# Count stage: who issues the stores of the planes, and when x and the root weights are loaded

## Chip, cores and metric

The kernel runs on one core of a Trainium2 chip. The metric is the device time of one execution in microseconds (us). The engines are TensorE (PE), VectorE (DVE), ScalarE (ACT), GpSimd (POOL) and SyncE (SP). SP does no arithmetic here: it only issues transfers. ACT can issue transfers too, between its own instructions. Transfers that SP issues run in DMA queue q1, those of ACT in q10.

## The reference

The model adds four blocks to x (1250 nodes by 768): a relational graph convolution (RGCN), a mixture of experts, a two-layer graph attention and an attention layer. The changed stage prepares the graph: from 40,000 edges (src, dst, type 0 to 7) it counts how many edges of each type go from each node to each other. The convolution then uses these counts:

```python
def _rgcn_conv(x, src, dst, etype, W, root, b):
    x_src = x[src]
    seg = dst * num_rel + etype
    sums = jax.ops.segment_sum(x_src, seg, num_segments=num_nodes * num_rel)
    cnt = jax.ops.segment_sum(jnp.ones((src.shape[0],), dtype=x.dtype), seg, num_segments=num_nodes * num_rel)
    mean = sums / jnp.maximum(cnt, 1.0)[:, None]
    mean = mean.reshape(num_nodes, num_rel, -1)
    out = jnp.einsum('nri,rio->no', mean, W)
    return out + x @ root + b
...
edge_index = jnp.stack([src, dst])
x = x + _L0_gnn_ref(_layernorm(x, axis=-1), edge_index, edge_type_8, L0_gnn_W1, L0_gnn_root1, ...)
x = x + _L0_ffn_ref(_layernorm(x, axis=-1)[None], ...)[0]
x = x + _L1_gnn_ref(_layernorm(x, axis=-1), edge_index, ...)
x = x + _L1_ffn_ref(_layernorm(x, axis=-1)[None], ...)[0]
```

## The kernel before

The count stage is `adjacency_phase`. The edges lie sorted by destination in DRAM (`edge_records`). The stage walks over 160 **blocks** of 8 destination nodes (`SMALL_BLOCKS`, `SMALL`). 16 blocks make a **round** of 128 destinations (`PER`; 10 rounds, numbered q from 0), 8 blocks make a **batch** (`BATCH`; 20 batches, numbered k from 0).

- **SP** loads the records of block b (L348) into `rec`, which holds two batches. It may load batch k once DVE has begun batch k - 2 (`batch_made`, k - 1). At block 16 it also issues the load of the root weights `w_raw` (L345, 2304 KB), at block 32 the two loads of the rows of x (L337 and L340, 3456 KB and 294 KB). Both go into q1 ahead of the records that follow.
- **DVE** waits for all 8 records of a batch (`rec_in`), subtracts a base (L385, `own`), and makes 3 chunks for every block: two one-hot tiles each (L394, L395). It may be at most 12 chunks, that is 4 blocks, ahead of PE (`HOT`, `products`). After batch 4 it takes the largest root weight (L401, `most`), after batch 7 it works out a scale (L405), after batch 10 it makes `w_lo` (L410).
- **PE** multiplies the tiles (L475, L476) into one of three PSUM sets: the counts of block b. Between blocks it works on the finished round before: at blocks 2 to 11 of a round it sums the degrees (L425), at blocks 2, 4 and 6 the planes in three thirds (L439), at 9, 11 and 13 it transposes the sums (L454).
- **ACT** copies the counts of each block from PSUM into `stage` (L545, two instructions), which holds two rounds. Between blocks i = 0 to 15 of a round it works off the round before in `after(q, i)`: at i = 0 to 7 it issues the store of plane i (L513, 320 KB in runs of 256 bytes); at 3, 5, 7 `keep` copies a third of the sums into `stage_all` (L493), on which PE waits before the next third; at 8 it issues the store of `stage_all` (L519); at 10, 12, 14 it makes the mask (L501) and at 14 issues its store (L505, `no_edge`). In `share_root` it issues at block 46 the write of `most` to DRAM (L527, `largest`: 128 partitions of 4 bytes), waits for it at block 49 (`most_out`) and reads it back as a row (L530); at blocks 68 to 73 it makes `w_hi`.
- Before ACT overwrites a half of `stage`, it waits for the 8 stores of round q - 2 (`stored`). A `keep` of its first third waits for the store of `stage_all` two rounds back (`all_out`).

After block 159 PE and ACT work off round 9 alone, with nothing beside it: the **tail**. The stage ends when all stores have landed; then the next phase (layer norm, L759 and following) starts behind a barrier.

## Time and profile before

| | |
|---|---|
| time, median of 3 runs | 4773.24 us (4770.1 to 4776.22) |
| the profiled execution | 4777.61 us, span 4776.0 us |
| PE busy | 4104.7 us (86%) |
| DVE busy | 2328.1 us (49%) |
| ACT busy | 1154.0 us (24%) |
| count stage in the trace | first block on DVE at 68.74 us, last ACT store issued at 363.55 us, next phase at 377.13 us |

The span is the time from the first to the last instruction in the trace; the profiled execution was 1.6 us longer than its span. Names such as `adj_acc` are the buffer names of the count stage with `adj_` ahead. "ACTq" and "SPq" rows are transfers being issued by that engine's instruction queue. "x8" is the number of instructions merged in a row.

### The profile page before, as it was taken

How to read it: one execution, taken by the hardware profiler on the slowest of the kernel's cores; microseconds unless marked ns; L12 is line 12 of the kernel's file. 1: busy time of each engine (PE TensorE's matmuls, PEld its weight loads, DVE VectorE, ACT ScalarE, POOL GpSimd, SP SyncE). 2: the span in 40 equal slices, each digit the busy share in tenths (PEclk: the TensorE clock that was granted, in tenths of full speed). 3: DMA queues.
4: the chain of work that ended last, by engine and by line, in shares of the span. 5: the costliest groups of instructions: out<-in, count | busy, mean ns of one | idle time of the engine just before them, and what ended most of it. 6: DMA issues, size and time to landing. Idle time of an engine off the chain costs nothing. (4 is left out here: it accounts for less than half of the span.)

```text
span 4776.0 us, 69972 instructions
## 1 busy us (share of the span) xinstructions
PE 4104.7 (86%) x26985; PEld 2731.2 (57%) x26985; DVE 2328.1 (49%) x4428; ACT 1154.0 (24%) x2197; POOL 256.5 (5%) x252
## 2 busy tenths in 40 slices
PE   3995999999994999999997996889378748879998
PEld 1663555555552555555554884458145437767777
DVE  7985333333335333333334444567723753357774
ACT  5551111111111111111111221224212301137772
POOL 0000000000000000000000000000200120012220
PEclk9997999999996999999998998999689859989999
DMA  3771112121211121111111102435232213233222
GB/s 99 137 159 53 53 52 53 53 53 53 53 43 63 47 53 54 52 52 53 53 33 37 40 20 91 139 114 162 84 108 71 84 69 112 93 72 85 68 46 89
DMA packets 323498, 347.43 MB, mean 73 GB/s; under 512 B 176755, under 2 KB 265787, under 8 KB 323054
## 3 DMA queue, kind: packets, MB, share of 16 engines
q1 hardware_dynamic: 187470, 251.53, 18.6%
q10 hardware_dynamic: 125584, 41.09, 4.0%
q0 software_dynamic: 10128, 50.35, 3.1%
q8 instruction: 229, 3.75, 0.3%
q14 instruction: 87, 0.71, 0.1%
HBM read 265.39 MB, written 77.37 MB: 72 GB/s over the span
## 5 line engine op out<-in xcount | busy, mean ns | idle before, releaser
L1018 PE MATMUL rgcn_sums<-rgcn_counts,x_part 128*128 128x512 f16 (+1 forms) x5760 | 1022.3, 339 | 5.1 <-issue 5.1
L1018 PEld LDWEIGHTS rgcn_sums<-rgcn_counts,x_part 128*128 128x128 f16 x5760 | 560.9, 98 | 458.4 <-issue 7.4
L990 PE MATMUL rgcn_prod<-w_hi,rgcn_m_hi 128*128 128x384 f16 x2160 | 705.4, 327 | 17.6 <-DVE rows L1093 17.6
L990 PE MATMUL rgcn_prod<-w_lo,rgcn_m_hi 128*128 128x384 f16 x2160 | 705.4, 327 | 0.0
L990 PE MATMUL rgcn_prod<-w_hi,rgcn_m_lo 128*128 128x384 f16 x2160 | 705.2, 326 | 0.0
L1048 ACT ACTIVATE rgcn_m_hi<-rgcn_mean 128x512 f16<-128x512 f32 (+1 forms) x324 | 173.0, 551 | 1724.1 <-DVE rgcn_mean L1082 1631.6
L1093 DVE SCALAR_TENSOR_TENSOR rows<-rgcn_prod,rgcn_unscale,rows 128x384 f32<-128x384 f32 x360 | 221.8, 617 | 567.3 <-PE rgcn_prod L990 567.2
L1082 DVE TENSOR_TENSOR rgcn_mean<-rgcn_sums,rgcn_inv 128x512 f32<-128x512 f32 (+1 forms) x288 | 161.0, 587 | 670.2 <-PE rgcn_sums L1018 660.2
L990 PEld LDWEIGHTS rgcn_prod<-w_hi,rgcn_m_hi 128*128 128x128 f16 x2160 | 211.7, 98 | 159.6 <-DVE rows L1093 19.2
L990 PEld LDWEIGHTS rgcn_prod<-w_hi,rgcn_m_lo 128*128 128x128 f16 x2160 | 211.7, 98 | 140.3 <-issue 1.0
L990 PEld LDWEIGHTS rgcn_prod<-w_lo,rgcn_m_hi 128*128 128x128 f16 x2160 | 211.6, 98 | 140.3 <-issue 0.8
L3100 ACT ACTIVATE attn_e<-attn_banks 128x384 f32<-128x384 f32 (+1 forms) x360 | 191.1, 531 | 133.5 <-PE attn_banks L3033 133.5
L3131 DVE TENSOR_REDUCE attn_least<-attn_banks 128x1 f32<-128x1250 f32 x120 | 174.9, 1457 | 80.4 <-PE attn_banks L3013 80.4
L3092 ACT ACTIVATE attn_p_hi<-attn_e 128x384 f16<-128x384 f32 (+1 forms) x360 | 203.3, 565 | 0.0
L1068 DVE TENSOR_TENSOR rgcn_m_lo<-rgcn_mean,rgcn_m_hi 128x512 f16<-128x512 f32 (+1 forms) x324 | 190.9, 589 | 25.0 <-ACT rgcn_m_hi L1048 11.4
L2359 PE MATMUL agg_banks<-gat_xl,agg_weight 128*128 128x258 f32 x800 | 176.4, 384 | 15.4 <-DVE agg_weight L2322 15.4
L2023 PE MATMUL proj_prod<-proj_w_hi,gat_g 128*128 128x384 f16 x640 | 158.2, 329 | 32.3 <-DVE proj_w_lo L2106 32.3
L395 DVE TENSOR_SCALAR adj_hot_key<-adj_ids,adj_own 128x640 f16<-128x640 f16 x480 | 181.6, 378 | 0.0
L2359 PEld LDWEIGHTS agg_banks<-gat_xl,agg_weight 128*128 128x128 f32 x800 | 152.9, 192 | 39.0 <-DVE agg_weight L2322 15.9
L2023 PE MATMUL proj_prod<-proj_w_hi,gat_f 128*128 128x512 f16 x480 | 144.0, 381 | 34.0 <-DVE proj_w_lo L2106 34.0
L3155 DVE TENSOR_TENSOR attn_p_lo<-attn_e,attn_p_hi 128x512 f16<-128x512 f32 (+2 forms) x240 | 142.2, 596 | 36.3 <-ACT attn_p_hi L3092 35.0
L3011 PE MATMUL attn_banks<-attn_k_twice,attn_q_both 128*128 128x512 f32 x360 | 139.4, 387 | 23.2 <-DMA attn_k_ones<-attn_qk 13.0
(424 smaller groups left out, 6822.7 us busy)
## 6 DMA issues: line engine op xcount, KB each, us to landing
rgcn_counts<-edge_counts SPq DMA_DIRECT2D x320, 128.0 KB, 2.1
w_raw<-L_gnn_W POOLq DMA_DIRECT2D x16, 2304.0 KB, 9.4
edge_counts<-adj_stage ACTq DMA_DIRECT2D x80, 320.0 KB, 4.0
agg_counts<-all_counts SPq DMA_DIRECT2D x80, 320.0 KB, 3.0
proj_none<-no_edge SPq DMA_DIRECT2D x20, 640.0 KB, 4.8
experts_raw<-L_ffn_W SPq DMA_DIRECT2D x8, 1152.0 KB, 5.9
rgcn_counts<-edge_counts SPq DMA_DIRECT2D x160, 56.5 KB, 1.8
rgcn_inv<-inverse_degrees POOLq DMA_DIRECT2D x32, 256.0 KB, 3.4
```

The costliest lines, as they stand in the source:

```text
L395: v.tensor_scalar(hot_key[:, n % HOT, :], ids[:, :], mine[:, 1:2], None, ALU.is_equal)\
L990: last = pe.matmul(prod[h][:, 0:HD], a[k][:, f, at], b[w_k][:, f, half(h)], start=f == 0 and b is w_hi and a is m_hi, stop=f == KB - 1 and ...
L1018: last = pe.matmul(sums[f][:, 0:width(c)], part[:, s, f * P:(f + 1) * P], counts[:, s % CS, 0:width(c)], start=s == 0 and part is x_hi, st ...
L1048: act.activation(m_hi[k][:, f, 0:width(c)], mean[:, f % 2, 0:width(c)], ACT.Copy)\
L1068: v.tensor_tensor(m_lo[k][:, f, 0:width(c)], mean[:, f % 2, 0:width(c)], m_hi[k][:, f, 0:width(c)], ALU.subtract).then_inc(m_lo_made, 1)
L1082: last = v.tensor_tensor(mean[:, f % 2, 0:width(c)], sums[f][:, 0:width(c)], inv[:, inv_row, 0:width(c)], ALU.mult)
L1093: v.scalar_tensor_tensor(out=out[:, t, half(h)], in0=prod[h][:, 0:HD], scalar=unscale[w_k][:, 0:1], in1=out[:, t, half(h)], op0=ALU.mult, ...
L2023: last = pe.matmul(prod[i % 4][:, 0:w], f[a][:, kb, t * P:(t + 1) * P], w_parts[b][j % 2][:, kb, 0:w], start=kb == 0 and (a, b) == (0, 0), ...
L2359: last = pe.matmul(banks[:, bank(g, k), 0:c + 2], weight[:, n % RING, k * P:(k + 1) * P], xl[:, s, at_head(h)], start=s == 0, stop=s == S - 1)
L3092: act.activation(p_hi[n % RING][0:m, 0:nt * P], e[n % ERING][0:m, 0:nt * P], ACT.Copy).then_inc(hi_s, 1)
L3100: act.activation(e[n % ERING][0:m, 0:nt * P], turned[n % 3][0:m, 0:nt * P], ACT.Exp, scale=HC ** -0.5).then_inc(exp_s, 1)
L3131: v.tensor_reduce(least[:, h % 2, t:t + 1], banks[:, bank:bank + 3, :].rearrange("p b c -> p (b c)")[:, 0:N], AXX, ALU.max, negate=True).t ...
```

## The change

The eight stores of the planes and the store of `stage_all` are taken out of ACT's `after` and given to SP. SP issues them in `store(q, i)`, one after each record load from block 32 on: store (q, i) of round q = b // 16 - 2 stands behind the load of block b. The first store of a round waits until the whole round is staged; the store of `stage_all` moves from i = 8 to i = 9 and waits for the three `keep`. The stores of the last two rounds follow behind the last record load. The loads of x move from block 32 to block 16, the root weights from 16 to 32. So the users of the root weights move by two batches: `most` to batch 6, the scale to batch 9, `w_lo` to batch 12; on ACT the write of `largest` from block 46 to 62, the wait for it from 49 to 70, `w_hi` from 68 to 84. ACT still issues the mask, `largest` and the inverse degrees.

```diff
--- before.py
+++ after.py
@@ -331,9 +331,20 @@
             @block.sync
             def _(sp):
                 def run():
+                    def store(q, i):
+                        to = slice(q * P, (q + 1) * P)
+                        if i == 0:
+                            sp.wait_ge(staged, (q + 1) * PER * 2)
+                        if i < R:
+                            sp.dma_start(c_dram[plane(i, 0)].rearrange("(m p) d -> p m d", p=P)[:, :, to],
+                                         stage[:, q % 2, :, i, :]).then_inc(stored[q % 2], 16)
+                        if i == R + 1:
+                            sp.wait_ge(kept, (q + 1) * len(THIRDS))
+                            sp.dma_start(ctot_dram.rearrange("(m p) d -> p m d", p=P)[:, :, to],
+                                         stage_all[:, q % 2, :, :]).then_inc(all_out[q % 2], 16)
                     for b in range(SMALL_BLOCKS):
                         k = b // BATCH
-                        if b == 4 * BATCH:
+                        if b == 2 * BATCH:
                             sp.dma_start(rows[:, 0:NT - 1, :], x[0:(NT - 1) * P, :].rearrange("(t p) d -> p t d", p=P))\
                                 .then_inc(x_in, 16)
                             sp.wait_ge(cleared, 1)
@@ -341,13 +352,18 @@
                         if k >= 2:
 
                             sp.wait_ge(batch_made, k - 1)
-                        if b == 2 * BATCH:
+                        if b == 4 * BATCH:
                             sp.dma_start(w_raw[:, :, :], root.rearrange("(k p) n -> p k n", p=P)).then_inc(root_in, 16)
                         sp.nop(nofuse=True)
                         start = sp.value_load(starts[0:1, b:b + 1], min_val=0, max_val=E)
                         sp.dma_start(rec[:, b % (2 * BATCH), :, :].rearrange("p a b -> p (a b)"),
                                      edge_dram[bass.ds(start * 4, SMALL_GROUP * 4)].rearrange("(p n) -> p n", p=P))\
                             .then_inc(rec_in[k % 2], 16)
+                        if b >= 2 * PER:
+                            store(b // PER - 2, b % PER)
+                    for q in range(rounds - 2, rounds):
+                        for i in range(PER):
+                            store(q, i)
                     sp.wait_ge(x_in, 32)
                 where_flag(sp, flag, run, False)
 
@@ -396,16 +412,16 @@
                                 .then_inc(hot_made, 1)
                         if k % 2 == 1 and k >= 3:
                             invert(k // 2 - 1)
-                        if k == 4:
+                        if k == 6:
                             v.wait_ge(root_in, 16)
                             v.tensor_reduce(most[:, :], w_raw[:, :, :].rearrange("p k n -> p (k n)"), AXX, ALU.max,
                                             apply_absolute_value=True).then_inc(most_made, 1)
-                        if k == 7:
+                        if k == 9:
                             v.wait_ge(most_in, 16)
                             v.tensor_reduce(top[:, :], most_row[:, :], AXX, ALU.max).then_inc(scaling, 1)
                             v.wait_ge(scaling, 1)
                             power_below(v, scaling, 1, top[:, :], powers[:, 0:1], scale[:, :])
-                        if k == 10:
+                        if k == 12:
                             v.wait_ge(w_hi_made, KB)
                             v.scalar_tensor_tensor(out=w_lo[0][:, :, :], in0=w_raw[:, :, :], scalar=scale[:, 0:1],
                                                    in1=w_hi[0][:, :, :], op0=ALU.mult, op1=ALU.subtract)
@@ -506,31 +522,21 @@
                                 .then_inc(none_out[q % 2], 16)
 
                     def after(q, i):
-                        to = slice(q * P, (q + 1) * P)
-                        if i == 0:
-                            act.wait_ge(staged, (q + 1) * PER * 2)
-                        if i < R:
-                            act.dma_start(c_dram[plane(i, 0)].rearrange("(m p) d -> p m d", p=P)[:, :, to],
-                                          stage[:, q % 2, :, i, :]).then_inc(stored[q % 2], 16)
                         if i in (3, 5, 7):
                             keep(q, (i - 3) // 2)
-                        if i == R:
-                            act.wait_ge(kept, (q + 1) * len(THIRDS))
-                            act.dma_start(ctot_dram.rearrange("(m p) d -> p m d", p=P)[:, :, to],
-                                          stage_all[:, q % 2, :, :]).then_inc(all_out[q % 2], 16)
                         if i in (10, 12, 14):
                             turned_back(q, (i - 10) // 2)
                     def share_root(b):
 
-                        if b == 46:
+                        if b == 62:
                             act.wait_ge(most_made, 1)
                             act.dma_start(most_dram.rearrange("(p o) -> p o", o=1), most[:, :]).then_inc(most_out, 16)
-                        if b == 49:
+                        if b == 70:
                             act.wait_ge(most_out, 16)
                             act.dma_start(most_row[:, :], most_dram.partition_broadcast(P)).then_inc(most_in, 16)
-                        if 68 <= b < 68 + KB:
+                        if 84 <= b < 84 + KB:
                             act.wait_ge(scaling, 5)
-                            act.activation(w_hi[0][:, b - 68, :], w_raw[:, b - 68, :], ACT.Copy, scale=scale[:, 0:1])\
+                            act.activation(w_hi[0][:, b - 84, :], w_raw[:, b - 84, :], ACT.Copy, scale=scale[:, 0:1])\
                                 .then_inc(w_hi_made, 1)
                     for b in range(SMALL_BLOCKS):
                         q, k, at = b // PER, b // PER % 2, slice(b % PER * SMALL, (b % PER + 1) * SMALL)
```

## Rows read from the trace of the kernel before

**Rows 1.** Windows by engine: us, busy (x), clock, DMA share, GB/s
```profile
180.00:200.00 20.00, 19.38 (x208) 13.99 (x207) 19.72 (x85) 13.18 (x32) 0.00 (x0) 1.00 0.61 135
```

**Rows 2.** ScalarE timeline: start, us, line; store of `stage_all`, every round
```profile
141.64 0.38 ACTq L519 DMA_DIRECT2D all_counts<-adj_stage_all  x1
...
176.83 0.38 ACTq L519 DMA_DIRECT2D all_counts<-adj_stage_all  x1
...
229.21 0.38 ACTq L519 DMA_DIRECT2D all_counts<-adj_stage_all  x1
...
256.74 0.38 ACTq L519 DMA_DIRECT2D all_counts<-adj_stage_all  x1
```

**Rows 3.** ScalarE timeline of an undisturbed round
```profile
213.68 0.34 ACTq L505 DMA_DIRECT2D no_edge<-adj_none_turned  x1
...
223.94 0.38 ACTq L513 DMA_DIRECT2D edge_counts<-adj_stage  x1
...
225.39 0.44 ACT L545 ACTIVATE adj_stage<-adj_acc 128x320 f16<-128x320 f32 x1 [0.21 <-PE adj_acc L476]
```

**Rows 4.** ScalarE timeline while x is loaded
```profile
104.32 5.68 ACTq L513 DMA_DIRECT2D edge_counts<-adj_stage  x1
...
110.04 0.60 ACT L493 ACTIVATE adj_stage_all<-adj_turned 128x512 f32<-128x512 f32 x1 [4.96 <-issue]
...
115.46 0.38 ACTq L519 DMA_DIRECT2D all_counts<-adj_stage_all  x1
```

**Rows 5.** DMA queues, window 100 to 104 us: packets, MB, share
```profile
q1 hardware_dynamic: 483, 1.48, 91.6%
q10 hardware_dynamic: 480, 0.12, 13.3%
```

**Rows 6.** ScalarE timeline around block 49
```profile
152.67 0.51 ACTq L527 DMA_DIRECT2D largest<-adj_most  x1
...
163.39 0.44 ACT L545 ACTIVATE adj_stage<-adj_acc 128x320 f16<-128x320 f32 x1 [8.08 <-DMA largest<-adj_most]
```

**Rows 7.** Source view of L1035, a like transfer later, x17: landing time
```profile
DMA to landing us min/median/max: 7.8/8.5/9.6
```

**Rows 8.** ScalarE timeline, end of the stage
```profile
347.18 4.22 ACTq L513 DMA_DIRECT2D edge_counts<-adj_stage  x4
...
355.34 2.81 ACTq L513 DMA_DIRECT2D edge_counts<-adj_stage  x2
...
363.16 0.35 ACTq L505 DMA_DIRECT2D no_edge<-adj_none_turned  x1
```

**Rows 9.** TensorE timeline, end of the stage; idle before in brackets
```profile
352.17 1.96 PE L439 MATMUL adj_turned<-adj_stage,ident_h 128*128 128x128 f16 x32 [1.48 <-ACT adj_stage_all L493]
...
355.98 1.07 PE L439 MATMUL adj_turned<-adj_stage,ident_h 128*128 128x128 f16 x16 [0.86 <-ACT adj_stage_all L493]
```

**Rows 10.** SyncE timeline: start, us, line, transfers
```profile
76.50 0.43 SPq L345 DMA_DIRECT2D w_raw<-L_gnn_root  x1
77.68 18.24 SPq L348 DMA_DIRECT2D adj_rec<-edge_records  x16
95.97 0.86 SPq L337 DMA_DIRECT2D rows<-x  x1
...
99.80 213.53 SPq L348 DMA_DIRECT2D adj_rec<-edge_records  x128
```

**Rows 11.** VectorE timeline: batches 2, 3 and 4 begin; the `w_lo` operation
```profile
91.28 0.22 DVE L385 TENSOR_TENSOR adj_own<-adj_rec,adj_base 128x72 f32<-128x72 f32 x1
...
102.55 0.22 DVE L385 TENSOR_TENSOR adj_own<-adj_rec,adj_base 128x72 f32<-128x72 f32 x1
...
122.33 0.16 DVE L385 TENSOR_TENSOR adj_own<-adj_rec,adj_base 128x72 f32<-128x72 f32 x1
...
221.12 5.01 DVE L410 SCALAR_TENSOR_TENSOR w_lo<-w_raw,adj_scale,w_hi 128x4608 f16<-128x4608 f32 x1
```

**Rows 12.** DMA issues, 0 to 460 us: KB, median us to landing
```profile
adj_rec<-edge_records SPq DMA_DIRECT2D x160, 6.0 KB, 2.0
```

## Prediction

> **What bounds the kernel now.** I read the page first: PE is busy 86% of the span, so I looked for the places where it is not. The change touches the count stage alone, from 69 us to the barrier ahead of 377 us, so the rest of the kernel is taken as moved in one piece. The windows view, in stretches of 20 us, shows what sets the pace of the stage: in an undisturbed stretch PE is busy 19.38 of 20 us [rows 1]. ACT is not the bound there (13.18 of 20).
>
> Second view: the ScalarE timeline. One instruction stands once in each round, the store of `stage_all`; the distance of two of them is the length of a round [rows 2]. From 176.83 to 229.21 are two rounds, 26.2 us each. From 141.64 to 176.83 it is 35.19 us, which is 9.0 too many. From 229.21 to 256.74 it is 27.53 us, 1.3 too many. The other rounds look like the regular ones. So an expected gain must come from three places: the round with 9.0 us too many, the first round with work beside it, and the tail. What happens in each:
>
> - **While x is loaded.** The store of plane 5 keeps ACT's issuer for 5.68 us; ACT stands idle for 4.96 us ahead of the `keep` that PE needs [rows 4]. In an undisturbed round the same store takes 0.38 us [rows 3]. From this store to the store of `stage_all` it takes 115.46 - 104.32 = 11.1 us against 229.21 - 223.94 = 5.3 us [rows 2 to 4]. This is 5.9 us lost. The reason is in the queues [rows 5]: while x flows, q1 and q10 pass 483 and 480 packets in 4 us, one for one, and since one of x is large, ACT's stores get 0.12 MB of 1.60.
> - **Block 49.** ACT waits 8.08 us until `largest` has landed: issued at 152.67, ACT goes on at 163.39, so it took up to 10.7 us [rows 6]. The same kind of transfer takes 7.8 to 9.6 us in 17 later cases [rows 7], so it is slow by itself. Blocks 46 to 49 leave it too little time.
> - **Tail.** The 8 stores of round 9 are issued from 347.18 to 358.15 us, 1.4 us each [rows 8], and the `keep` stand between them. PE waits 1.48 and 0.86 us for two `keep` [rows 9].
>
> **The change part by part.**
>
> 1. *Stores leave ACT, undisturbed rounds: 0.* A store takes 0.38 us to issue [rows 3], and ACT issues it while its own arithmetic of that block still runs; after it ACT waits for PE anyway. If that cover were missing it would be 9 x 0.38 = 3.4 us a round, but PE at 19.38 of 20 [rows 1] leaves no room for it. So 26.2 us a round stay.
>
> 2. *x at block 16: +5.9 us gained.* x then flows before the first store exists (block 16 is the first at which round 0 is whole). x is issued at 76.5 instead of the root weights. From Rows 5, 1.48 MB in 4 us, its 3.84 MB take 10.4 us: until about 89. The records of batch 2 stand behind it in q1. SP issues them from 76.5 + 3.8 (the distance from x to the next record, 95.97 to 99.80) = 80.3, at 18.24/16 = 1.14 us each [rows 10]: the last at 88.3, landed 2.0 us later [rows 12], at 90.3. DVE wants them at 91.28 [rows 11]. Cost taken 0. Bounds: 0 and 1.3 us, if they come at the 1.3 us each that SP needed in the stretch behind x; this loss would count in full, because DVE sets the pace before block 16.
>
> 3. *Root weights at block 32, with the stores behind them: 1.7 us lost.* This is a new collision, now inside one queue. SP has issued 16 more records by 80.3 + 18.2 = 98.6 (or 101). Root weights 99 to 106 (2.36 MB at the same rate, 6.4 us), then 8 stores at 1.4 to 1.5 us, about 12 us: until 118. The records of batch 4 stand between these stores and land at 117.8 to 120. DVE wants them at 122.33 - 5.9 = 116.4 [rows 11]. DVE is late by 1.4 to 3.6 us. It may be 4 blocks ahead of PE, and a block costs it (102.55 - 91.28)/8 = 1.4 us [rows 11], so the lead is 5.6 us. That covers blocks 28 to 31, but blocks 32 and 33, light for PE, then run at DVE's pace. PE loses 0.7 to 2.6 us. I take 1.7. Bounds: 0 (lead suffices) and 6 (no lead). ACT's wait for the stores of round 0 at block 32, near 121, falls together with this and is in the bound.
>
> 4. *SP in regular rounds: 0.* SP's work of a round is 16 records at 1.14 and 9 stores at 0.38: 21.7 us of 26.2. A batch with 8 stores takes 8 x 1.52 = 12.2 us, limited by the transfers some 13, while each batch may be loaded two batches (26 us) ahead. SP waits on `staged` at the first store of a round, up to 4 blocks, with 7 records behind it. These 6 us + 13 us + landing 2 stay under 26. Cover that is gone costs here: see the rival on the slower side.
>
> 5. *Wait for `largest` from block 49 to 70: +7.7 us gained.* In block positions it is issued at the end of i = 14 and awaited at i = 6 of the next round: from 213.68 + 0.4 to 225.4, 11.3 us [rows 3], against up to 10.7 [rows 6] and 7.8 to 9.6 [rows 7]. No wait is left, so the 9.0 us go. But DVE's reduction of the root weights, as long as `w_lo` (5.01 us, [rows 11]), costs what `w_lo` costs a round later, 1.3 us (27.53, [rows 2]); before, this was hidden in the long wait. 9.0 - 1.3 = 7.7. Bounds: 4 (the landing takes 3.7 us longer than PE's slack allows, because SP's stores start 2 us behind it) and 9.
>
> 6. *Tail: +2.0 us gained.* PE no longer waits for the two `keep`: 1.48 + 0.86 = 2.3 us [rows 9]. ACT issues the mask's store (363.16, [rows 8]) that much sooner. Late next are the transfers: 8 stores, `stage_all` and mask fill the tail. With SP the store of `stage_all` queues right behind the planes, so they don't end much later; I take 2.0, bounds 0 and 2.3.
>
> 7. *Moved scale, `w_hi`, `w_lo`:* the same place in a round, two batches later, ready by block 104 of 160. 0.
>
> Sum: 5.9 - 1.7 + 7.7 + 2.0 = 13.9 us. Against the profiled execution 4777.6 - 13.9 = 4763.7; that one lies 4.4 us above the median of the runs. From the median: 4773.2 - 13.9 = **4759 us**. With the best ends (5.9 + 9 + 2.3) it is 4756, with the poor ones (5.9 - 1.3 - 6 + 4 + 0) 4771.
>
> **A rule weighed.** The Trainium skill, "DMA: Bandwidth & Descriptors", section "Queues, rings and completion order", says that a DMA engine takes turns between the queues packet by packet. The trace agrees, with 483 against 480 packets [rows 5]. The same page, section "Issuing engines are not separate DMA queues", says that issuing from another engine saves only the time it takes to initiate a DMA. By it alone the move would be worth PE's waits for the held `keep` and nothing more; that is the second rival.
>
> **Rivals.**
>
> *Records starve behind root and stores (point 3 at its poor end).* For it: one queue now holds root, stores and records. Against it: a lead of 5.6 us and loads up to 26 us ahead. Price: 6 instead of 1.7, and 1.3 of point 2: 4759 + 5.6 = 4765.
>
> *Only the issue time is saved.* The wait for `largest` stays, since SP's stores start right behind it, as ACT's did. PE gains 1.48 + 0.86 in the tail [rows 9] and up to the 4.96 us of the held `keep` [rows 4]: 7.3 us, so 4766. Against it: 11.3 us of room, and 17 of 17 later landings under 9.6 us [rows 3, 7].
>
> *Slower: SP becomes the bound.* The place is the batch with 8 pairs of record and store. The point from which it decides: a pair over (26.2 - 8 x 1.14 - 0.4)/8 = 2.1 us. If issuing a store on a full queue and the record's own time add up, a pair costs 1.4 + 1.14 = 2.5 us, a round 20.3 + 9.5 = 29.8 us, 3.6 more than PE's 26.2. Over 8 rounds 29 us lost against 14 gained: 4788. Against it: SP's own record time passes while the queue drains, so they overlap; ACT's queue held several stores before it blocked (0.38 us for single ones [rows 3]).
>
> *It does not do what it says:* the stores still leave late enough for ACT to wait on `stored`. This is possible at block 32 only, and part of the first rival.
>
> **How the numbers follow.** The forecast holds 0.66 (4755 to 4763), the starved records 0.14 (4763 to 4769), issue time only 0.10 (4766), SP the bound 0.06 (4780 and more); 0.04 for something outside these steps, half of it slower. The range: 4753 (best ends and the spread of the runs, 3 us) to 4769, which leaves out the slower cases and some of the edges. About 0.2%, 9.5 us, is what a measurement of this kernel tells from no change: faster means under 4763.7. That is 0.66 x 0.95, a third of the starved records, a quarter of the third case, 0.02 of the rest: 0.72. Slower over 4782.8: 0.07. Between: 0.21.
>
> **What would show it.** In the ScalarE timeline no wait on `largest` and no idle for "issue"; the rounds at 26.2 us, with two of 27.5. At block 16 DVE does not wait for records (point 2), at block 32 it does, by 1.4 to 3.6 us, and PE on DVE by less (point 3). In the tail PE has no gap ahead of the planes, and the mask's store comes 2.3 us closer to the last block. SP's records of a batch end well before DVE takes them. It would be wrong if DVE waits for records in every round, if ACT waits at block 70 or on `stored`, or if rounds differ from 26.2 where nothing above says so.

## The result and the profile after

The changed kernel takes 4761.16 us (median of 10 runs, 4756.45 to 4761.67), the kernel before 4773.09 us beside it (10 runs, 4770.1 to 4776.22). The medians lie 11.9 us apart. The ratio is 0.9973, with a 95% interval of 0.9964 to 0.9983: 12.9 us less, between 8 and 17. Forecast were 4759 us and 13.9 us less. The time lies inside the range and on the side with 0.72. Whether the steps behind it hold has to be read from the trace.

The page of the kernel after, its two queues (packets, MB, share):

```profile
q1 hardware_dynamic: 304110, 284.30, 21.8%
...
q10 hardware_dynamic: 8944, 8.32, 0.6%
```

The planes now go through q1, SP's queue: q10, ACT's, is left with 8944 packets. The busy times say nothing about where 13 us went (PE 4102.7 us now, 4104.7 before). The ScalarE timeline does. This time the mask's store (`no_edge`, L521, before it was L505) marks the rounds, since it stayed on ACT, and the table load of the next phase closes the stage. Kernel after (start, us, line; idle before in brackets):

```profile
120.29 0.35 ACTq L521 DMA_DIRECT2D no_edge<-adj_none_turned  x1
...
172.93 0.33 ACTq L521 DMA_DIRECT2D no_edge<-adj_none_turned  x1
...
200.97 0.33 ACTq L521 DMA_DIRECT2D no_edge<-adj_none_turned  x1
...
333.20 0.33 ACTq L521 DMA_DIRECT2D no_edge<-adj_none_turned  x1
...
347.17 0.33 ACTq L521 DMA_DIRECT2D no_edge<-adj_none_turned  x1
...
363.24 1.28 ACT L819 ACT_TABLE_LOAD   x1 [16.10 <-PEq L74]
```

The same marks of the kernel before, beside the two of [rows 3] and [rows 8]:

```profile
126.10 0.35 ACTq L505 DMA_DIRECT2D no_edge<-adj_none_turned  x1
...
152.28 0.34 ACTq L505 DMA_DIRECT2D no_edge<-adj_none_turned  x1
...
187.47 0.35 ACTq L505 DMA_DIRECT2D no_edge<-adj_none_turned  x1
...
345.99 0.34 ACTq L505 DMA_DIRECT2D no_edge<-adj_none_turned  x1
...
377.13 1.28 ACT L813 ACT_TABLE_LOAD   x1 [14.00 <-PEq L74]
```

The differences give the account. First mark: 126.10 - 120.29 = 5.8 us sooner. Second round: 26.48 (the mark behind it is at 146.77) against 26.18, 0.3 lost. The long round, with `largest` at its start: 200.97 - 172.93 = 28.04 against 187.47 - 152.28 = 35.19, 7.15 gained. It is the round of the reduction only in its effect: DVE reduces the root weights a round earlier, from 154.77 on in the kernel after, and PE runs short of tiles just behind the mark at 172.93. From the last regular mark to the next phase: 363.24 - 333.20 = 30.04 against 377.13 - 345.99 = 31.14, 1.1 gained. That is 13.8 us. The other rounds are 26.17 to 26.25 us before and 26.16 to 26.21 after, with one of 27.53 and 27.51, and bring 0.1 more. The stage is 13.9 us shorter.

The span fell by 16.4 us, from 4776.0 to 4759.6. The other 2.5 us lie outside the stage, where nothing was changed. The run e0 below has the same stage to 0.1 us and a span of 4767.1. So the time outside the stage moves by 7.5 us between two executions of the same code, and what follows is read from the stage's end in the trace.

What was waited for, from 69 us to the stage's end. Kernel after (engine and line, what it waited for: us in total, times, longest):

```profile
DVE adj_own L401 <- DMA adj_rec<-edge_records: 15.0, 4, 12.5
```

Kernel before, the same view:

```profile
ACT adj_stage_all L493 <- issue: 15.8, 6, 5.0
...
PE adj_turned L439 <- ACT adj_stage_all L493: 11.9, 4, 5.1
...
ACT adj_stage L545 <- DMA largest<-adj_most: 8.1, 1, 8.1
```

Before, ACT was held six times ahead of a `keep`, and PE waited for it four times, 11.9 us in all. After, none of these three rows is in the view. What has come is in the row of the kernel after: DVE waits for records. 12.5 us of its 15.0 are the start of the stage, and the kernel before has them as well (12.51, just ahead of this window). New are the other three waits, at batches 4, 5 and 6, 2.5 us together.

How ACT's held issues became a loss of PE shows in the TensorE timeline of the kernel before, at the two `keep` that PE waited for longest, and in the windows of the second (PE, PEld, DVE, ACT and POOL busy, granted clock, DMA share, GB/s):

```profile
110.69 1.89 PE L439 MATMUL adj_turned<-adj_stage,ident_h 128*128 128x128 f16 x16 [4.42 <-ACT adj_stage_all L493]
...
166.18 3.59 PE L439 MATMUL adj_turned<-adj_stage,ident_h 128*128 128x128 f16 x32 [5.12 <-ACT adj_stage_all L493]
```

```profile
164.00:168.00 4.00, 1.82 (x18) 1.82 (x19) 0.00 (x0) 2.17 (x6) 0.00 (x0) 0.60 0.99 165
168.00:172.00 4.00, 4.00 (x32) 2.91 (x31) 1.61 (x6) 0.59 (x2) 0.00 (x0) 0.55 0.57 108
```

PE idles for 4.42 and 5.12 us, and then it works more slowly: the 32 matmuls take 3.59 us, where the same ones take 1.96 us one round later. Its granted clock, 1.00 before, has fallen to 0.50 during the idle stretch, the lower of its two levels (1.2 of 2.4 GHz), and is back at 1.00 from 172 us on. I estimate the price from windows of 1 us, PE's busy time times what the clock lacks to 1.00: 1.4 us behind the first idle stretch, 2.7 us behind the second. This closes both sums: 4.4 + 1.4 is the 5.8 us of the first mark, and 5.1 + 2.7 with the 1.3 us of the reduction makes 9.1, against the 9.0 us that the long round had too many. In the kernel after, the clock is 1.00 in every window in which PE works. So some 4.2 of the 13.9 us are not waiting, but work at half the clock behind the waiting. The prediction has no word of this.

### The profile page after: what moved, and what is told of

It reads as the page before. It is cut to its first block and busy times, and to the rows that moved or that the text cites. A ratio compares the mean times of both kernels' runs of the same rounds, so it can differ in the third digit from the quotient of the medians.

```text
span 4759.6 us, 69972 instructions
## 1 busy us (share of the span) xinstructions
PE 4102.7 (86%) x26985; PEld 2729.2 (57%) x26985; DVE 2328.2 (49%) x4428; ACT 1154.4 (24%) x2197; POOL 256.4 (5%) x252
## 3 DMA queue, kind: packets, MB, share of 16 engines
q10 hardware_dynamic: 8944, 8.32, 0.6%
```

## The experiments

All numbers in us. "Mark" is the first mask's store; then come the round after it, the long round, the tail from one mask's store to the last, the start of the next phase, and the time that PE lost to the lower clock, estimated as above. The kernel before, run beside each group, took 4778.7 us (e0 to e3), 4771.2 (e4 to e7), 4773.2 (e8, e9) and 4785.4 (e10, one run), so whole times are comparable within a group only.

| kernel | mark | 2nd round | long round | tail | next phase | against before | clock |
|---|---|---|---|---|---|---|---|
| before | 126.10 | 26.18 | 35.19 | 17.17 | 377.13 | | 4.2 |
| after | 120.29 | 26.48 | 28.04 | 13.97 | 363.24 | -13.9 | 0 |
| e0: after once more | 120.36 | 26.48 | 27.94 | 13.98 | 363.20 | -13.9 | 0 |
| e1: wait 5 blocks later | 125.97 | 26.19 | 31.60 | 17.01 | 373.19 | -3.9 | 3.2 |
| e2: after, stores on ACT | 124.49 | 26.19 | 30.83 | 17.18 | 371.37 | -5.8 | 1.5 |
| e3: before, stores on SP | 120.28 | 28.67 | 33.50 | 13.97 | 370.94 | -6.2 | 1.7 |
| e4: root at block 40 | 120.32 | 26.19 | 27.48 | 13.97 | 362.43 | -14.7 | 0 |
| e5: reduction in thirds | 120.10 | 26.20 | 26.78 | 13.97 | 361.29 | -15.8 | 0 |
| e6: 2 stores more in the tail | 120.06 | 26.43 | 28.39 | 13.97 | 366.63 | -10.5 | 0 |
| e7: planes of rounds 0 to 7 twice | 120.10 | 38.47 | 43.97 | 13.97 | 458.39 | +81.3 | 15 |
| e8: `largest` meets the stores | 120.02 | 26.68 | 28.43 | 13.98 | 367.63 | -9.5 | 1.7 |
| e9: e2 with root at block 48 | 120.07 | 34.70 | 31.69 | 17.18 | 376.16 | -1.0 | 3.3 |
| e10: e2 with root at block 40 | 120.13 | 26.18 | 32.59 | 17.18 | 368.67 | -8.5 | 1.7 |

**e0, the changed kernel as it is.** No edit.

> The changed kernel once more, beside the three kernels that do a part of it. From its trace the count stage gains 13.9 us up to the start of the next phase (377.20 to 363.31): 5.8 in the first round with work beside it, minus 0.3 a round later, 7.2 in the round with the wait for `largest`, 0.1, and 1.1 in the tail. Expected 12 to 14 us under the kernel before, and the same places again. If the gain sat elsewhere (the span moved by 16.4 us, so 2.5 us lay outside the stage), the 2.5 us outside would come back; I expect that they don't.

4765.92 us, ratio 0.9974 (0.9965 to 0.9984). Mark and next phase as after: 363.20. The size of the gain holds, and so does the stage as the measure.

**e1: only the wait moved, by 5 blocks, in the kernel before.**

```diff
-                        if b == 49:
+                        if b == 54:
                             act.wait_ge(most_out, 16)
```

> The kernel before with one edit: ACT waits for `largest` at block 54 instead of 49. Theory of point 5: the transfer is slow by itself (up to 10.7 us), eight blocks are 11.3 us, so the wait goes: the long round falls from 35.2 to 27.5 us, time 7.7 us under before (4765). Rival (issue time only): ACT's own stores stand behind `largest` in q10 and the DMA engines stay clogged, so that the stores of ACT block it anyway: round at 31 us or more, gain 4 us or less.

4773.53 us, ratio 0.9991 (0.9982 to 1.0). The long round is 31.60, not near 27.5. ScalarE timeline of e1:

```profile
152.54 0.53 ACTq L527 DMA_DIRECT2D largest<-adj_most  x1
...
158.98 3.66 ACTq L513 DMA_DIRECT2D edge_counts<-adj_stage  x1
...
162.76 0.60 ACT L493 ACTIVATE adj_stage_all<-adj_turned 128x512 f32<-128x512 f32 x1 [3.03 <-issue]
```

ACT no longer waits for `largest`. But a store of a plane, issued 6 us behind it, holds ACT's issuer for 3.66 us, and the `keep` behind it is 3.03 us late. So `largest` seems to hold up the queue itself, and not only the one who waits for it; e8 below tests this. The position of the wait gives 3.9 us, half of what I had put down to it; the other reading that I had written down, a round of 31 us or more and a gain of 4 us or less, is the one that came.

**e2: the changed kernel with its stores back on ACT.** x early, root later, the wait at block 70; `store` on SP is gone.

```diff
                     def after(q, i):
+                        if i < R:
+                            act.dma_start(c_dram[plane(i, 0)].rearrange("(m p) d -> p m d", p=P)[:, :, to],
+                                          stage[:, q % 2, :, i, :]).then_inc(stored[q % 2], 16)
```

> The changed kernel with the stores given back to ACT (x at block 16, root weights at 32, `largest` at 62 and 70 as in the change). Theory: the order of the loads and the longer room for `largest` give 5.9 and 7.2 us, but the root weights now flow in q1 beside ACT's stores of round 0 and hold ACT as x did, for 6.4 instead of 10.4 us: 5.9 x 6.4 / 10.4 = 3.6 us lost; the tail is as before. 5.9 - 3.6 + 7.2 = 9.5 us under before (4764), and one store of round 0 with an issue of 2 us or more. Rival (the queue that the stores are in does not matter but for the tail): 12.8 us under before (4760).

4775.06 us, ratio 0.9995 (0.9986 to 1.0004): no difference that a measurement can tell. The stage is 5.8 us shorter, where I had expected 9.5. ScalarE timeline of e2, stretches of round 1 and of the long round:

```profile
104.54 3.74 ACTq L513 DMA_DIRECT2D edge_counts<-adj_stage  x1
...
108.33 0.60 ACT L493 ACTIVATE adj_stage_all<-adj_turned 128x512 f32<-128x512 f32 x1 [3.03 <-issue]
...
183.67 4.50 ACTq L513 DMA_DIRECT2D edge_counts<-adj_stage  x1
...
188.29 0.60 ACT L493 ACTIVATE adj_stage_all<-adj_turned 128x512 f32<-128x512 f32 x1 [3.86 <-issue]
```

In round 1 the root weights, now issued at block 32, do to ACT's stores what x did before: a store takes 3.74 us to issue instead of 5.68 [rows 4]. So x was moved out of the way, and another load stood in its place. The two moved loads, without the stores, give 1.6 us of the 5.8 at the mark.

**e3: the kernel before with its stores on SP.** x, root and the waits stay where they were.

```diff
+                        if b >= 2 * PER:
+                            store(b // PER - 2, b % PER)
...
-                        if i < R:
-                            act.dma_start(c_dram[plane(i, 0)].rearrange("(m p) d -> p m d", p=P)[:, :, to],
-                                          stage[:, q % 2, :, i, :]).then_inc(stored[q % 2], 16)
```

> The kernel before with the stores given to SP alone; x stays at block 32, root weights at 16, `largest` at 46 and 49. Theory: ACT is free of the stall of 5.9 us, but x (10.4 us) now stands in q1 ahead of stores and the records of batch 4, which land at about 122 us where DVE wants them at 116.4: PE loses some 4 us. The wait for `largest` stays (9.0 us), the tail gives 1.1. 5.9 - 4 + 1.1 = 3 us under before (4770). Rival (the stores on SP are what the change lives from): 10 us or more under before.

4771.29 us, ratio 0.9985 (0.9976 to 0.9994). The mark comes at 120.28, all 5.8 us sooner, though x is still loaded at block 32. The price stands elsewhere: x, 16 records and the stores now share q1, and DVE waits at batch 4. VectorE and ScalarE timeline of e3:

```profile
119.89 0.23 DVE L401 TENSOR_TENSOR adj_own<-adj_rec,adj_base 128x72 f32<-128x72 f32 x1 [3.31 <-DMA adj_rec<-edge_records]
...
160.11 1.43 ACT L551 ACTIVATE adj_stage<-adj_acc 128x320 f16<-128x320 f32 x4 [7.29 <-DMA largest<-adj_most]
```

The second round takes 28.67. The wait at block 49 is still there with 7.29 us. The two halves, e2 with 5.8 and e3 with 6.2 us, make 12.0; together they make 13.9. From e3 I had expected 3 us: x in the queue of the stores costs 2.5 and not 4, and the long round, which I had left as it was, is 1.7 shorter.

**e4: root weights 8 blocks later still.**

```diff
-                        if b == 4 * BATCH:
+                        if b == 5 * BATCH:
```

> The changed kernel with the root weights loaded at block 40 instead of 32. Theory (point 3): DVE waits 1.2 us for the records of batch 4 because they stand in q1 behind the root weights (6.4 us) and the stores; PE loses 0.3 us of it (the round from 120.29 to 146.77 is 26.48). Without them ahead: no wait of DVE at batch 4, the round at 26.2. Rival: the stores alone make the records late; DVE still waits a microsecond. In time 0.3 us, not to be seen.

4758.58 us in one run; the stage ends at 362.43. DVE no longer waits at batch 4 (it waits 0.99 us at batch 5, and PE loses nothing by it), the second round is 26.19 and the long one 27.48. This is the cost of point 3, measured: 0.3 in the one round and 0.5 in the other, 0.8 us together.

**e5: the root load at block 40, the reduction and `w_lo` in three parts each, over three batches.**

```diff
-                        if k == 6:
+                        if k in (6, 7, 8):
+                            third = slice((k - 6) * 2, (k - 5) * 2)
+                            v.tensor_reduce(mosts[:, k - 6:k - 5], w_raw[:, third, :].rearrange("p k n -> p (k n)"), AXX,
+                                            ALU.max, apply_absolute_value=True).then_inc(most_made, 1)
...
-                        if k == 12:
+                        if k in (14, 15, 16):
```

> A version that may beat the changed kernel: root weights at block 40; the reduction of the root weights on DVE in three parts behind batches 6, 7, 8, `w_lo` in three parts behind batches 14, 15, 16 (`largest` at block 78, awaited at 86, scale behind batch 11, `w_hi` at 100). Theory: each operation of 5 us takes DVE's lead of 5.6 us and lets PE run dry in blocks 0 to 2 of the next round: 1.9 and 1.3 us in rounds of 28.04 and 27.51. Parts of 1.7 us stay inside the lead: all rounds at 26.2, 3.2 us better, and 0.3 for the records: count stage 17.4 us shorter than before, time 16 to 17 us under before. Rival: the long rounds are caused by the transfer of `largest` clogging the queues, not by DVE: then a round of some 27.5 to 28 stays where `largest` is.

4757.88 us (7 runs, 4752.8 to 4760.67), ratio 0.9973 (0.9961 to 0.9984). The stage ends at 361.29, 1.9 us sooner than after and 1.1 sooner than e4; I had expected 3.5. Three rounds still carry 0.5 to 0.7 us (26.78, 26.64, 26.82), so a third of the reduction is not free either. In the whole time it can't be told from the changed kernel.

**e6: two planes of the last round stored twice**, the second time to a part of the array that nothing reads.

```diff
+                        if i < R and (q, i) in twice:
+                            sp.dma_start(c_dram[plane(i, 1)].rearrange("(m p) d -> p m d", p=P)[:, :, to],
+                                         stage[:, q % 2, :, i, :]).then_inc(again[q % 2], 16)
```

> The changed kernel with planes 2 and 5 of the last round stored twice (the second time to an unused part of the buffer). Theory: the tail is bound by the transfers, which run without a gap from the last block on; two more at 1.4 to 1.5 us each: the next phase starts 2.9 us later, while PE's and ACT's last rows stay where they are. Rival: the tail is bound by PE, ACT and the mask's store (PE's gaps, point 6): no change, as in the 2.3 us of cover that the prediction assumed.

ScalarE timeline of e6:

```profile
347.27 0.33 ACTq L527 DMA_DIRECT2D no_edge<-adj_none_turned  x1
...
366.63 1.28 ACT L827 ACT_TABLE_LOAD   x1 [19.39 <-PEq L74]
```

The last mask's store doesn't move (347.27), the next phase comes 3.4 us later: 1.7 us for each store. So the transfers bound the tail, and not ACT or PE. In the kernel after, the windows say so too (PE, PEld, DVE, ACT and POOL busy, clock, DMA share, GB/s):

```profile
344.00:348.00 4.00, 1.85 (x21) 1.26 (x18) 1.22 (x2) 1.72 (x3) 0.00 (x0) 1.00 1.07 218
348.00:352.00 4.00, 0.00 (x0) 0.00 (x0) 0.00 (x0) 0.00 (x0) 0.00 (x0) 0.73 1.10 341
352.00:356.00 4.00, 0.00 (x0) 0.00 (x0) 0.00 (x0) 0.00 (x0) 0.00 (x0) 0.50 0.02 3
```

From 348 to 352 us no engine computes, and the DMA engines are full. Then for 11 us neither computes nor moves anything to speak of, until the next phase begins at 363.24. The same 11 us lie behind the last transfers in the kernel before (366 to 377.13) and in e6 (355 to 366.63). So the next phase follows the end of the transfers at a fixed distance; what fills that distance no run here takes apart, and it is nearly as long as the whole gain of this change.

**e7: every plane of rounds 0 to 7 stored twice**, again to the unread part. Beside e6:

```diff
-        twice = [(rounds - 1, i) for i in (2, 5)]
+        twice = [(q, i) for q in range(rounds - 2) for i in range(R)]
```

> The changed kernel with every plane of rounds 0 to 7 stored twice (second time to an unused part), to reach the point at which SP becomes the bound. Theory: a record with two stores takes 3.0 us, over the 2.1 us of the prediction's point; a round of SP is 8 x 3.0 + 10 = 34 us against PE's 26.2. SP ends its last record near 370 instead of 309 us, the last block comes some 48 us later: 4809 us. Rival: loading two batches ahead and the lead of DVE absorb it, or transfers run faster than 1.4 us when SP keeps the queue full: under 15 us.

4856.18 us in one run, with rounds of 37.5 to 38.5 us and one of 43.97. SyncE timeline of e7, a record with its two stores and the next record, and its wait row for 150 to 300 us:

```profile
153.98 0.48 SPq L364 DMA_DIRECT2D adj_rec<-edge_records  x1
154.50 0.44 SPq L341 DMA_DIRECT2D edge_counts<-adj_stage  x1
154.98 0.66 SPq L344 DMA_DIRECT2D edge_counts<-adj_stage  x1
...
157.09 0.36 SPq L364 DMA_DIRECT2D adj_rec<-edge_records  x1
```

```profile
DVE adj_own L408 <- DMA adj_rec<-edge_records: 50.7, 6, 14.9
```

A record with two stores takes 3.1 us of q1 (153.98 to 157.09), 3.3 on average, as one in each round takes 4.6. DVE waits 50.7 us for records in 6 waits. The mechanism of the slower rival exists, and it decides between the 1.65 us that a pair takes in the changed kernel and 3.1 us. Its size I had too small: I expected rounds near 34, and they are 37.6. SP's own timeline has it, from 252.06 to 289.84 us: 26.3 us for the 8 records with stores where I had 24, and 11.5 for the rest of the round where I had 10.

**e8: the changed kernel with `largest` issued where SP's stores begin.**

```diff
-                        if b == 62:
+                        if b == 67:
...
-                        if b == 70:
+                        if b == 76:
```

> The changed kernel with `largest` issued at block 67 and awaited at block 76, so that it flows while SP issues the stores of round 2 (182.4 to 196 us); in the changed kernel it ran ahead of them (173.6). Theory: the 4-byte writes slow the packets of both queues, not only their own, so 1 or more of SP's stores take 3 to 6 us to issue (5.96 with doubled stores) and the transfer takes over 10 us; ACT does not pay for it since it issues no store, and PE loses at most 1 us, because the records are loaded two batches ahead. Rival: only the queue that holds `largest` is held; SP's stores keep to 0.45 us, and nothing changes at all. Under the theory ACT alone may wait a little at block 76 (room of 13.3 us).

4762.42 us in one run; the long round is 28.43, the one behind it 30.18, and the stage ends 4.4 us later than after. SyncE timeline of e8, then its window (columns as in e6, without POOL):

```profile
186.00 4.14 SPq L359 DMA_DIRECT2D adj_rec<-edge_records  x1
```

```profile
186.00:190.00 4.00, 4.00 (x47) 2.87 (x46) 3.44 (x16) 2.20 (x7) 1.00 1.25 39
```

`largest` is issued at 180.85, and 5 us later SP's queue is held for 4.14 us, while the DMA engines are full and move only 39 GB/s (1.25 is the DMA share). So SP's queue is held by these writes just as ACT's was. That alone costs PE nothing: its 4.00 us are busy, and here the theory held. But I had allowed PE to lose 1 us at most in all, and the stage lost 4.4. The 4 us that PE loses in the round behind stand behind this hold. The row of `largest` arrives late for VectorE, an effect of my wait at block 76. VectorE timeline of e8:

```profile
200.77 0.28 DVE L421 TENSOR_REDUCE adj_top<-adj_most_row 128x1 f32<-128x128 f32 x1 [3.10 <-DMA adj_most_row<-largest]
```

PE then idles, and from 204 to 208 us its clock is lowered.

**e9: e2 with the root weights at block 48.**

```diff
-                        if b == 4 * BATCH:
+                        if b == 6 * BATCH:
```

> The kernel with stores on ACT and x at block 16 (e2), with the root weights at block 48 instead of 32. In e2 the first mask stood at 124.5 us, against 126.1 before and 120.3 in the changed kernel. Theory: these 4.2 us are the root weights flowing in q1 beside ACT's stores of round 0; without them the first mask stands at 120.3 to 120.6, with the stores still on ACT. Rival: ACT's own stores are enough to hold it in round 1: 123 us or later.

One run, 4771.03 us. The mark comes at 120.07, so stores on ACT cost nothing in round 1 when no large load flows beside them. But the root weights now meet the stores of the next round, and the round takes 34.70 us. ScalarE timeline of e9:

```profile
127.02 5.25 ACTq L513 DMA_DIRECT2D edge_counts<-adj_stage  x1
```

A load of 2.36 MB moved by 16 blocks, one round, meets the same stores of the next round. The stage is 1.0 us shorter than before, worse than e2.

**e10: e2 with the root weights at block 40, half a round away from both.**

```diff
-                        if b == 4 * BATCH:
+                        if b == 5 * BATCH:
```

> The kernel e2 (stores of the planes on ScalarE, x at block 16, `largest` at 62 and its wait at 70) with the root weights at block 40, half a round after e2 and half a round before e9. In e2 they are issued at 97.11 and the stores of round 0 from 96.5 to 114 run into them (3.74 us for one issue); in e9 they are issued at 119.62 and the stores of round 1 from 121.26 on run into them (5.20 and 5.25 us). At block 40 SyncE issues them near 108 to 111, and 2.36 MB at the rate of e2 flow for some 6.4 us, until 114 to 118: between the plane stores of one round (the last near 108) and those of the next (121). Theory A (stores on ScalarE cost only where a large load or `largest` is in flight with them): every issue of a plane's store before 180 us takes under 1.5 us, the first mask's store is at 120.0 to 120.4, the second round at 26.2, the round of the reduction still near 30.8 and the last at 17.2, since the wait for `largest` and the tail aren't touched; the next phase begins at 371.4 - 4.3 = 367.1, so that a placed load gives 10 of the 13.9 us without moving a store. Theory B (stores belong off ScalarE whatever else flows; a placed load only moves the loss): some issue of a plane's store in the first two rounds still takes over 3 us, and the next phase begins at 369.5 or later.

One run, 4765.18 us; its stage ends at 368.67, 8.5 us sooner than before. The load now falls between the plane stores of two rounds: it is issued at 108.67, the last store of round 0 at 108.02. The mark is at 120.13 and the next two rounds take 26.18 each, with every store of a plane on ACT. The first theory holds there. The third of the stage's losses stays, and is larger than in e2. ScalarE timeline of e10:

```profile
179.32 4.63 ACTq L513 DMA_DIRECT2D edge_counts<-adj_stage  x1
...
184.07 0.60 ACT L493 ACTIVATE adj_stage_all<-adj_turned 128x512 f32<-128x512 f32 x1 [4.00 <-issue]
```

The round takes 32.59, where e2 has 30.83, so the 367.1 that I expected became 368.67. The clock accounts for the difference of 1.8 us. TensorE timeline of e2 (first row) and of e10, then a window of e10:

```profile
188.95 1.96 PE L439 MATMUL adj_turned<-adj_stage,ident_h 128*128 128x128 f16 x32 [3.32 <-ACT adj_stage_all L493]
```

```profile
184.72 2.79 PE L439 MATMUL adj_turned<-adj_stage,ident_h 128*128 128x128 f16 x32 [3.45 <-ACT adj_stage_all L493]
```

```profile
186.00:188.00 2.00, 2.00 (x18) 1.76 (x16) 0.00 (x0) 0.00 (x0) 0.00 (x0) 0.50 1.17 248
```

PE idles almost equally long in both, 3.32 and 3.45 us, but in e2 the clock stays at 1.00 behind it, and in e10 it is 0.50 from 186 to 189 us, 1.7 us by the estimate. The length of the one idle stretch does not tell which way it goes: in e1 the clock fell behind 2.48 us. Against the changed kernel 5.4 us are missing: 4.6 in this round and 1.0 in the tail, less 0.2 elsewhere.

## Why the prediction came out, point by point

The time came out 2.2 us above the forecast, and the stage is shorter by the 13.9 us of the sum. That the sum came out so exactly is luck in part: two terms have another size, and their errors of 0.9 us each cancel. The causes of the two largest terms were put down in part wrongly, and the lower clock, in both of them, is in no step. Their sizes held all the same, because they were read off the lengths of rounds, which contain whatever causes it.

1. *Regular rounds, 0.* Held: 26.17 to 26.25 us before, 26.16 to 26.21 after.

2. *x sooner, +5.9.* The size held, 5.8, and DVE finds the records of batch 2 at 91.33 without a wait (91.28 before, [rows 11]), so the poor bound of 1.3 was not touched. The cause was named too narrowly. In e2 x comes just as early, and the mark gains only 1.6, since the root weights take its place; in e3 x comes as late as before, and the mark gains all 5.8. What brings this term is that no store on ACT meets a large load. Its size is PE's wait of 4.42 us and the 1.4 us of lowered clock behind it. Moving the stores does it (e3), and so does placing both loads clear of them (e10, mark at 120.13); x at block 16 by itself, with the root weights at 32 behind it, does not. In the changed kernel the stores do it, and x at block 16 spares the next round the 2.5 us that it costs in e3 (28.67 against 26.18).

3. *Root weights at block 32, -1.7.* Mis-sized: it costs 0.8 (e4), of which 0.3 is in the round that I had named. The step that failed is the time at which the records of batch 4 land. VectorE timeline of the kernel after, batches 4, 5 and 6 begin:

```profile
117.80 0.23 DVE L401 TENSOR_TENSOR adj_own<-adj_rec,adj_base 128x72 f32<-128x72 f32 x1 [1.22 <-DMA adj_rec<-edge_records]
...
130.03 0.23 DVE L401 TENSOR_TENSOR adj_own<-adj_rec,adj_base 128x72 f32<-128x72 f32 x1 [0.87 <-DMA adj_rec<-edge_records]
...
143.50 0.23 DVE L401 TENSOR_TENSOR adj_own<-adj_rec,adj_base 128x72 f32<-128x72 f32 x1 [0.42 <-DMA adj_rec<-edge_records]
```

DVE waits 1.22 us at batch 4, below the 1.4 to 3.6. It also waits at batches 5 and 6, of which the prediction knows nothing, and by these the other 0.5 us reach PE. DVE begins batch 6 at 143.50, in e4 at 142.74. From there on it is busy almost without a break through the reduction, and the long round ends 57.5 us later in four executions (after, e0, e6, e8) and 57.4 in e4: what DVE is late at batch 6, PE is late at the end of that round. So the loss of a late record was hidden by the lead, and was paid only where the reduction used the lead up. In the SyncE timeline the collision itself is as expected:

```profile
96.71 0.43 SPq L356 DMA_DIRECT2D w_raw<-L_gnn_root  x1
...
99.60 3.40 SPq L359 DMA_DIRECT2D adj_rec<-edge_records  x1
...
104.56 2.75 SPq L359 DMA_DIRECT2D adj_rec<-edge_records  x1
```

The root weights are issued at 96.71, 2 us ahead of my 98.6 to 101, and then records are held for 3.40 and 2.75 us, here on an engine that computes nothing.

4. *SP in regular rounds, 0.* Held for the length of the rounds, with a store on SP at 0.45 us instead of 0.38, and 1.67 us on average for a pair of record and store (129.91 to 143.28, one of the 8 takes 2.1) where 1.52 stood. But the cover is thinner than "well before DVE takes them": batches 5 and 6 come late, see point 3.

5. *The wait for `largest`, +7.7.* The size held: 7.15, and 7.7 without the 0.5 of point 3. The attribution missed, and so did a number in its bound. I gave the whole term to the position of the wait. e1 moves only that and the stage gains 3.9; e2, with all of the 8 blocks, leaves the round at 30.83; with the stores on SP it is 28.04. So of 7.15 us, 4.4 come from the distance and 2.8 from ACT no longer issuing stores behind it; from e10, with the root load clear, it would be 2.6 and 4.6 (32.59). The two splits differ by the lower clock, which e2 escapes and e10 does not. The 9.0 us themselves are PE's wait of 5.1, 2.7 of clock and 1.3 of the reduction, and not ACT's 8.08. And SP's stores don't start 2 us behind `largest`, but 9 us. ScalarE timeline of the kernel after, then SyncE's:

```profile
173.59 0.33 ACTq L533 DMA_DIRECT2D largest<-adj_most  x1
```

```profile
172.07 10.32 SPq L359 DMA_DIRECT2D adj_rec<-edge_records  x7
182.43 0.43 SPq L339 DMA_DIRECT2D edge_counts<-adj_stage  x1
```

When the first store is issued, `largest` has had 8.8 us, as long as the transfers of [rows 7] take. e8 takes this distance away, and the queue is held again.

6. *Tail, +2.0.* Mis-sized: 1.1. PE and ACT got more than the 2.3 us that I allowed, the last mask's store comes 3.2 us closer to the one before (13.97 against 17.17). But the transfers end the stage, as e6 shows, and they give back only 1.1. I had named them as late next and then took nearly the whole 2.3; the lower half of the bound was the one to take.

7. *Moved scale, 0.* Held; no wait stands at these lines.

The rival "only the issue time is saved" had more in it than its 0.10. The Trainium skill, "DMA: Bandwidth & Descriptors", section "Issuing engines are not separate DMA queues", counts the time to initiate a DMA as what another engine saves. By the trace that time is not a fixed 0.38 us: with a large load in flight it is 3.7 to 5.7 us, behind `largest` 3.66 to 4.63. With these in place of 0.38 the rule explains most of the 8.1 us between e2 and the changed kernel: 7.1 us of them lie ahead of the tail, 1.5 of these as lowered clock behind PE's wait, and 1.0 in the tail. The rival's time missed for another reason: the wait for `largest` did go.

What stays open: what decides that the clock falls behind PE's wait in e10 and not in e2. And whether `largest` needs the stores to leave ACT: in every run with the stores on ACT the next store of a plane follows it within 2 us, and no run issues it a few blocks earlier, clear of the stores on both sides. That rival to the move, e10 with a third transfer placed, was not tried.

## What to carry to other kernels

An engine that both computes and issues transfers can be charged far more than the 0.4 us of an issue, here up to 5.7 us, and its arithmetic waits that long too: look at the longest issue of a line, not at its usual one, and at what large load or small-piece write is in flight then. A load can be placed clear of the stores (8.5 of 13.9 us here, with the wait moved too); behind a write in small pieces the stores cost nothing here once they were on an engine that computes nothing and whose own loads run ahead (e8, 4.14 us held with PE busy); whether placing would do for that too was not tried. Where the engine that sets the pace is made to wait, look at its granted clock behind the wait as well: here that was 4.2 of the 13.9 us. Where a stage ends with transfers, a gap closed on a computing engine shortens it only by what the transfers leave.

## What the runs showed of the hardware that was not expected

- 128 pieces of 4 bytes (`largest`) slow the packets of every queue, not only their own. In e8 all queues together move 39 GB/s at a full DMA share for 4 us, and SP's next issue is held for 4.14 us. In e7 SP's store is held longer still, for 5.96 us from 203.78 on, at 87 GB/s. That the writes do this, and not something else in flight, rests on when it happens: 5 to 7 us behind the issue of `largest` in e1, e2, e8, e10 and in e7. Windows of e7, same columns, again without POOL:

```profile
202.00:206.00 4.00, 0.00 (x0) 0.00 (x0) 0.00 (x0) 0.00 (x0) 0.50 1.86 87
```

- PE had nothing to do in this window, and its granted clock is 0.50 in it. Where PE worked again behind a shorter idle stretch, it ran at this clock for about 3 to 5 us: in the kernel before, 32 matmuls took 3.59 us behind an idle 5.12 us, and 1.96 otherwise.
- The stores of planes, in runs of 256 bytes, move 211 to 218 GB/s (336 to 348 us of the kernel after) when the DMA engines have nothing else to do, 1.5 us for each one of 320 KB.
- Time outside the stage differs by 7.5 us between two executions of the changed kernel, half of what this change brings, while their stages end 0.04 us apart. The whole time, from 10 runs each, told the gain to about 5 us.
